# Selective scan in two token halves: PSUM ring, products with B on GpSimd, one y bank pair at a time

### Which function is being tuned?

```python
x = x + tanh(g_xattn[0]) * attention_layer(layernorm(x), ctx)
x = x + tanh(g_ffn[0]) * ternary_ffn(layernorm(x))        # silu(gate) * up, 704 wide
x = x + tanh(g_xattn[1]) * ssm(ctx, layernorm(x))         # the scan
x = x + tanh(g_ffn[1]) * product_key_experts(layernorm(x))
```

```python
def step(state, xs):
    d_t, B_t, C_t, u_t = xs
    dA = jnp.exp(d_t[..., None] * A)
    state = state * dA + (d_t * u_t)[..., None] * B_t[:, None, :]
    y_t = jnp.einsum('ben,bn->be', state, C_t)
    return (state, y_t)
y = y + D[None, :, None] * u
y = y * jax.nn.silu(z)          # z is the layernorm of x after two layers
```

### Which lines change?

The tokens are scanned in two halves of 512 (two batches each), for every state and channel group: 64 units of 512 tokens instead of 32 of 1024, 16 in each stage. ScalarE writes the decays into a ring of three PSUM banks, VectorE scans there in place and multiplies with C from there. GpSimd makes the products with B, both channel groups at once, in a ring of four states, with 4 rows of B and of C in flight. The sum y uses two PSUM banks; after the first half ScalarE copies it to SBUF. To restart the recurrence at the start of each batch, delta is set to 1e27 there (and A kept at most -1e-24), so that the decay is 0. In the FFN, ScalarE's scaled copy of the gate goes; VectorE reads the gate from PSUM in its place. The loops over stages are unrolled, and the order of work within a stage is new. The turned tiles of stages 1 to 3 go through the PSUM bank of the attention products.

```diff
...
-NPB = DS // B
+HB = B // 2
+HT = HB * S
+NPB = DS // HB
 UNITS = NPB * NC
-SLOTS = 4
+BANKS = 3
+STATES = 4
+SLOTS = 8
...
-        dA = arena[:, 0:4 * T].rearrange("p (s t) -> p s t", s=SLOTS)
-        dBu = arena[:, 4 * T:8 * T].rearrange("p (s t) -> p s t", s=SLOTS)
-        hs = arena[:, 8 * T:10 * T].rearrange("p (s t) -> p s t", s=2)
+        y_half = arena[:, 0:T].rearrange("p (b l e) -> p b l e", b=HB, l=TB)
+        dBu = arena[:, 4 * T:8 * T].rearrange("p (s c t) -> p s c t", s=STATES, c=NC)
         hc = arena[:, 10 * T:14 * T].rearrange("p (s t) -> p s t", s=SLOTS)
-        bbc = arena[:, 14 * T:16 * T].rearrange("p (s t) -> p s t", s=2)
-        cbc = arena[:, 16 * T:18 * T].rearrange("p (s t) -> p s t", s=2)
+        bbc = arena[:, 14 * T:16 * T].rearrange("p (s t) -> p s t", s=STATES)
+        cbc = arena[:, 16 * T:18 * T].rearrange("p (s t) -> p s t", s=STATES)
...
-        yT_ps = ps[:, 0:4, :].rearrange("p b (l e) -> p b l e", l=TB)
+        yT_ps = ps[:, 0:HB, :].rearrange("p b (l e) -> p b l e", l=TB)
+        h_ps = ps[:, HB:HB + BANKS, :]
...
+            def spread_b(g):
+                half, state, slot = g // DS, g % DS, g % STATES
+                if g >= STATES:
+
+                    sp.wait_ge(dbu_ready, g - STATES + 1)
+                sp.dma_start(bbc[:, slot, :], scratch[state:state + 1, half * HT:half * HT + HT].broadcast_to([P, HT]))\
+                    .then_inc(b_loaded[slot], 16)
+
+            def spread_c(g):
+                half, state, slot = g // DS, g % DS, g % STATES
+                if g >= STATES:
+
+                    sp.wait_ge(hc_ready, (g - STATES + 1) * NC)
+                sp.dma_start(cbc[:, slot, :], scratch[DS + state:DS + state + 1, half * HT:half * HT + HT].broadcast_to([P, HT]))\
+                    .then_inc(c_loaded[slot], 16)
+
+            sp.wait_ge(xd_stored, 32)
+            for g in range(2):
+                spread_b(g)
+            for g in range(2 * DS):
+                if g + 2 < 2 * DS:
+                    spread_b(g + 2)
+                spread_c(g)
...
+            def times_b(g):
+                half, slot = g // DS, g % STATES
+                pool.wait_ge(b_loaded[slot], 16 * (g // STATES + 1))
+                if g >= STATES:
+
+                    pool.wait_ge(scanned, (g - STATES + 1) * NC)
+                pool.tensor_tensor(dBu[:, slot], du[:, :, half * HT:half * HT + HT],
+                                   bbc[:, slot, :].unsqueeze(1).to_broadcast([P, NC, HT]), ALU.mult).then_inc(dbu_ready, 1)
+
+            pool.wait_ge(du_ready, NC)
+            for g in range(STATES):
+                times_b(g)
+            for b in range(B):
+                for n in range(NPB):
+                    if n == NPB - 2 and b < B - 1:
+                        power((b + 1) * TB, TB, b * 2 + 3)
+                    if b * NPB + n + STATES < 2 * DS:
+                        times_b(b * NPB + n + STATES)
+                power(b * TB, TB, b * 2 + (4 if b < B - 1 else 3))
...
+            def decay(b, k):
+                g = b * UNITS + k
+                half, state, c = g // (DS * NC), g // NC % DS, g % NC
+                if g >= BANKS:
+
+                    act.wait_ge(hc_ready, g - BANKS + 1)
+                act.activation(h_ps[:, g % BANKS, :], delta[:, c, half * HT:half * HT + HT], ACT.Exp,
+                               scale=A[:, c * DS + state:c * DS + state + 1]).then_inc(da_ready, 1)
+
+            def gate(b, i):
+
+                m, s = chunk(i), i % 2
+                act.wait_ge(gu_ps, b * NI + i + 1)
+                if i >= 2:
+
+                    act.wait_ge(hdn_ready, b * NI + i - 1)
+                act.activation(th[0:m, s, :], ps[0:m, 6 + s, 0:S], ACT.Tanh, scale=half_gs[0:m, i:i + 1])\
+                    .then_inc(gate_act, 1)
+
+            def save_y():
+                act.wait_ge(y_added, HB * UNITS)
+                for i in range(HB):
+                    act.copy(y_half[:, i], yT_ps[:, i]).then_inc(y_saved, 1)
+
+            for b in range(B):
+                more = b < B - 1
+                decay(b, 0)
+                if b:
                     gate_x(b - 1, b * 2 + 2)
+                decay(b, 1)
                 if more:
                     normed(xl, (b + 1) * TB, 1, xl_ready)
-                gate(1)
-                decay(3)
-                decay(4)
-                gate(2)
+                decay(b, 2)
+                if b == HB:
+                    save_y()
+                gate(b, 0)
+                decay(b, 3)
                 if more:
                     copy_qk(b + 1)
-                if not first:
+                gate(b, 1)
+                decay(b, 4)
+                gate(b, 2)
+                decay(b, 5)
+                if more:
+                    softmax_exp(b + 1)
+                gate(b, 3)
+                decay(b, 6)
+                if more:
+                    copy_xlT(b + 1)
+                decay(b, 7)
+                gate(b, 4)
+                decay(b, 8)
+                if more:
+                    normalise(b + 1)
+                gate(b, 5)
+                decay(b, 9)
+                if more:
+                    copy_attT(b + 1)
+                decay(b, 10)
+                decay(b, 11)
+                decay(b, 12)
+                if b:
                     copy_zT(b - 1)
-                gate(3)
-                decay(5)
-                decay(6)
-                gate(4)
-                decay(7)
-                if more:
-                    softmax_exp(b + 1)
-                    copy_xlT(b + 1)
-                gate(5)
-                if more:
-                    normalise(b + 1)
-                    copy_attT(b + 1)
+                decay(b, 13)
+                if more:
                     normed(xl, (b + 1) * TB, b * 2 + 3, xl2_ready)
+                decay(b, 14)
+                if more:
                     copy_x2T(b + 1)
-
-            merged(0, True, first=True)
-            with act.Fori(1, B - 1) as b:
-                merged(b, True)
-            merged(B - 1, False)
+                decay(b, 15)
...
+            for c in range(NC):
+                softplus(c)
+                dve.memset(delta[:, c, 0:T:S], FAR).then_inc(far_ready, 1)
...
-                def times_b(k):
-                    state, c = k // NC, k % NC
-
-                    dve.wait_ge(b_loaded[state % 2], b * (NPB // 2 * 16) + 16 * (state // 2 + 1))
-                    dve.tensor_tensor(dBu[:, k % SLOTS, :], du[:, c, :], bbc[:, state % 2, :], ALU.mult)\
-                       .then_inc(dbu_ready, 1)
-
-                def scan(k):
-                    dve.wait_ge(da_ready, b * UNITS + k + 1)
-                    dve.wait_ge(dbu_ready, b * UNITS + k + 1)
-                    if k >= 2:
-
-                        dve.wait_ge(hc_ready, b * UNITS + k - 1)
-                    dve.tensor_tensor_scan(hs[:, k % 2, :], dA[:, k % SLOTS, :], dBu[:, k % SLOTS, :], 0.0,
-                                           ALU.mult, ALU.add).then_inc(scanned, 1)
-
-                def times_c(k):
-                    state = k // NC
-                    dve.wait_ge(c_loaded[state % 2], b * (NPB // 2 * 16) + 16 * (state // 2 + 1))
-
-                    dve.wait_ge(scanned, b * UNITS + SLOTS + k + 1)
-
-                    dve.wait_ge(y_added, b * UNITS + k + 1)
-                    dve.tensor_tensor(hc[:, k % SLOTS, :], hs[:, k % 2, :], cbc[:, state % 2, :], ALU.mult)\
-                       .then_inc(hc_ready, 1)
...
+            def scan(b, k):
+                g = b * UNITS + k
+                dve.wait_ge(da_ready, g + 1)
+                dve.wait_ge(dbu_ready, g // NC + 1)
+                dve.tensor_tensor_scan(h_ps[:, g % BANKS, :], h_ps[:, g % BANKS, :], dBu[:, g // NC % STATES, g % NC, :], 0.0,
+                                       ALU.mult, ALU.add).then_inc(scanned, 1)
+
+            def times_c(b, k):
+                g = b * UNITS + k
+                state = g // NC
+                dve.wait_ge(c_loaded[state % STATES], 16 * (state // STATES + 1))
+
+                dve.wait_ge(scanned, g + 1)
+                if g >= SLOTS:
+
+                    dve.wait_ge(y_added, g - SLOTS + 1)
+                dve.tensor_tensor(hc[:, g % SLOTS, :], h_ps[:, g % BANKS, :], cbc[:, state % STATES, :], ALU.mult)\
+                   .then_inc(hc_ready, 1)
+
+            def hidden(b, i):
+                m, s = chunk(i), i % 2
+                dve.wait_ge(gate_act, b * NI + i + 1)
+                dve.scalar_tensor_tensor(ga[0:m, s, :], th[0:m, s, :], 1.0, ps[0:m, 6 + s, 0:S], ALU.add, ALU.mult)\
+                   .then_inc(ga_scaled, 1)
+                dve.wait_ge(ga_scaled, b * NI + i + 1)
+                dve.scalar_tensor_tensor(hdn[0:m, i, :], ps[0:m, 6 + s, S:2 * S], both_s[0:m, i:i + 1], ga[0:m, s, :],
+                                         ALU.mult, ALU.mult).then_inc(hdn_ready, 1)
+
+            def x2(b):
+                feed.begin(b)
```

(302 more changed lines are left out.)

56 lines of the change are left out of this document (13 added, 43 removed).

### What did one profiled run look like?

How to read it: one execution, slowest core, us unless ns; L and a number is a source line. 1 busy time by engine, 2 the same in 40 slices (tenths; PEclk the granted TensorE clock), 3 DMA queues, 4 the chain that set the end, 5 groups by cost and what they waited for, 6 DMA issues and landing times. The chain is left out here.

```text
span 448.0 us, 6431 instructions
## 1 busy us (share of the span) xinstructions
PE 341.5 (76%) x2216; PEld 276.3 (62%) x2216; DVE 347.6 (78%) x770; ACT 148.2 (33%) x248; POOL 32.2 (7%) x43
## 2 busy tenths in 40 slices
PE   4674746497777977397649069897996999999897
PEld 1213635375656755276537058786895888988786
DVE  4924899987999799989998438884994889498720
ACT  2448664308531465117400324321131114211200
POOL 5040100011000200011000160000000000000000
PEclk9655989879885988798878659999997999999989
DMA  7597012222222042302210000101021020102100
GB/s 193 186 361 280 3 47 94 94 95 89 99 94 95 0 144 94 108 30 94 95 47 0 0 0 2 37 1 37 0 60 37 0 60 0 35 0 59 30 9 23
DMA packets 16437, 30.58 MB, mean 68 GB/s; under 512 B 2568, under 2 KB 10848, under 8 KB 16160
## 3 DMA queue, kind: packets, MB, share of 16 engines
q1 hardware_dynamic: 12720, 25.11, 17.3%
q10 hardware_dynamic: 3456, 5.04, 3.3%
q0 software_dynamic: 240, 0.16, 0.2%
HBM read 25.97 MB, written 1.18 MB: 61 GB/s over the span
## 5 line engine op out<-in xcount | busy, mean ns | idle before, releaser
L703 DVE TENSOR_TENSOR_SCAN sb_arena<-sb_arena 128x1024 f32<-128x1024 f32 x32 | 73.0, 2282 | 0.0
L1042 PE MATMUL ps<-sb_ident,sb_arena 128*128 128x128 f32 x256 | 41.6, 317 | 27.1 <-DVE sb_arena L713 27.1
L1163 PE MATMUL ps<-sb_e_up,sb_arena 128*128 128x256 f32 x256 | 57.1, 382 | 0.8 <-DVE sb_arena L810 0.8
L1042 PEld LDWEIGHTS ps<-sb_ident,sb_arena 128*128 128x128 f32 x256 | 35.2, 165 | 34.0 <-DVE sb_arena L713 29.9
L1143 PE MATMUL ps<-sb_arena,sb_e_down 128*128 128x256 f32 x256 | 56.0, 379 | 0.1
L1163 PEld LDWEIGHTS ps<-sb_e_up,sb_arena 128*128 128x128 f32 x256 | 48.1, 190 | 7.9 <-DVE sb_arena L810 1.0
L1143 PEld LDWEIGHTS ps<-sb_arena,sb_e_down 128*128 128x128 f32 x256 | 48.6, 190 | 6.9 <-ACT sb_du L540 0.3
L1053 PE MATMUL ps<-sb_x2T,sb_gate_w 128*128 128x256 f32 (+1 forms) x96 | 29.7, 437 | 28.2 <-DVE sb_hdn L722 27.5
L810 DVE TENSOR_TENSOR sb_arena<-sb_arena,ps 128x2048 f32<-128x2048 f32 x8 | 18.3, 2286 | 30.4 <-PE ps L1155 30.4
L713 DVE TENSOR_TENSOR sb_arena<-sb_arena 128x1024 f32<-128x1024 f32 x32 | 38.9, 1217 | 0.4
L694 DVE TENSOR_TENSOR sb_arena<-sb_du,sb_arena 128x1024 f32<-128x1024 f32 x32 | 38.2, 1205 | 1.1 <-issue 0.8
(11 more groups left out here) (139 smaller groups left out, 477.2 us busy)
## 6 DMA issues: line engine op xcount, KB each, us to landing
sb_arena<-bc_scratch SPq DMA_DIRECT2D x32, 512.0 KB, 3.9
sb_arena<-sb_arena SPq DMA_DIRECT2D x32, 96.0 KB, 2.2
sb_e_down<-e_downT ACTq DMA_DIRECT2D x1, 2048.0 KB, 10.7
sb_e_up<-e_up ACTq DMA_DIRECT2D x1, 2048.0 KB, 19.4
sb_x<-x SPq DMA_DIRECT2D x1, 1024.0 KB, 8.3
out<-sb_delta SPq DMA_DIRECT2D x8, 128.0 KB, 1.7
sb_gate_w<-gate_wT SPq DMA_DIRECT2D x1, 704.0 KB, 7.6
sb_up_w<-up_wT SPq DMA_DIRECT2D x1, 704.0 KB, 8.7
```

The lines of the kernel that those rows point to most:

```text
L703: dve.tensor_tensor_scan(hs[:, k % 2, :], dA[:, k % SLOTS, :], dBu[:, k % SLOTS, :], 0.0, ALU.mult, ALU.add).then_inc(scanned, 1)
L1042: last = pe.matmul(yT_ps[:, t // TB, t % TB, c * P:c * P + P], hc[:, k % SLOTS, t * P:t * P + P], ident[:, :], is_transpose=True, start=Fa ...
L1163: last = pe.matmul(out_ps[s], GT[:, r, s * P:s * P + P], e_up[:, r, :], start=(r == 0), stop=(r == ROWS - 1))
```

### How fast was the old version?

| what | value |
|---|---|
| time, median of 3 runs | 450.25 us (447.92 to 450.93) |
| profiled execution | 449.55 us, its span 448.0 us |
| busy in the span | TensorE 341.5 us, VectorE 347.6, ScalarE 148.2, GpSimd 32.2 |
| first scan starts, last scan starts | 58.0 us, 239.1 us |
| mean granted TensorE clock | 0.870 of full speed |

### Did it help?

Change in run time: -5.1%.

| | time, median | ratio to before (95% interval) | profiled span |
|---|---|---|---|
| before | 450.27 us (447.92 to 450.93) | | 448.0 us |
| changed | 427.26 us (425.77 to 427.98) | 0.9494 (0.945 to 0.9537) | 424.0 us |

Both medians are of four runs; the ratios take only runs within 1.5% of the quickest of the same kernel, and those of the experiments are against 13 further runs of the kernel before, with a median of 449.16 us.

A forecast was written before the change was run, and what follows sets the result against it. The prediction took VectorE as the limit of the four scan stages, busy 44.0 of 46.5 us in the second. Its terms, -24 + 12 + 2.5 - 8, gave about -17 us, hence 433 us, range 421 to 447 us.

The forecast's parts named there:

- what stays on VectorE at its undisturbed length: Scan stages: 64 scans of about 1.22 us each, 78 us against 73.0, and 64 products with C 44 us against 38.9.
- VectorE's work shrinks by 24 us: Scan stages: 38.2 us of products with B leave VectorE; shorter, more numerous instructions return part, leaving about 24 us less.
- The gate read from PSUM: VectorE's gate, read from PSUM, was to add some 1.5 us.
- The gaps between a scan and its product with C: Each product with C stands right behind its scan: 64 short gaps on VectorE, estimated at 0.04 us, 2.5 us.
- VectorE idles about 4 us at each of three stage borders: GpSimd's layernorm power queues behind a product awaiting the stage's last scan; 12 us in all, with some waits for gates.
- The first scan waits 2.5 us for GpSimd's first product: At the start of the scan stages, VectorE's first scan waits 2.5 us for GpSimd's first product with B.
- The waits for the FFN sum and for silu(z) go: FFN sum's wait for TensorE and most of the 5.3 us after the last stage for silu(z) vanish, 8 us together.
- The way to the other side: TensorE falls behind, VectorE stalls about 1 us at five or six places per stage; 456 us, slower by over 1% 0.07.

### Why was the prediction right, and where its terms were off?

The forecast was 433 us (421 to 447) for a kernel that measured 450.3 us before and 427.3 us after: right in direction and within the range, 5.7 us short in size.

**The main cause is the products with B that left VectorE, and they could leave without harm only because the ring of decays and states lies in PSUM.** VectorE was busy 44.0 of the 46.5 us of a scan stage, so what leaves it leaves the span. Three runs show that neither part does it alone. The changed kernel with only the products put back on VectorE took 446.3 us (ratio to before 0.996, interval 0.991 to 1.000). The old kernel with only the products moved to GpSimd, all operands in SBUF, took 467.3 us (1.041). The changed kernel with only the ring moved from PSUM to SBUF took 470.2 us (1.045). Both together take 427.3 us. In the two slow ones the scans and products with C grew by 48 and 44 us: a product with C of 1.22 us took 2.86 us where a GpSimd product of 2.39 us was under way, and went on only when that was done. With the ring in PSUM a scan took 1.222 us (1.212 to 1.232 in all 64) and a product with C 0.686 us (0.672 to 0.693), GpSimd's product 2.357 us (2.347 to 2.367 in all 32), and none was held up.

This is the step that the forecast took without a reason. It priced what stays on VectorE at its undisturbed length and never said why it should keep that length beside a running GpSimd product; neither the place of the ring nor two SBUF inputs stands in it, as a condition or as a rival. The same sum would have served the kernel with the ring in SBUF, which took 470.2 us. That the premise held is the merit of the change and, for the forecast, luck.

The Trainium skill, in SBUF — State Buffer, section "Who interferes with whom", has this as a rule: a VectorE instruction with two SBUF inputs contends with a GpSimd instruction that reads SBUF, for a lock that one holds at a time, the order of issue decides which of the two blocks, and a VectorE instruction with at most one SBUF input, outside the two-port modes, does not contend. The traces agree on all three counts, with 2.86 us against 1.22 us for the two-input case and 0.686 us for the one-input case.

The steps of the forecast:

- *VectorE's work shrinks by 24 us, as 38.2 us of products leave and shorter instructions cost more in sum.* Right in kind, close in size. Scans went from 73.0 to 78.2 us and products with C from 38.9 to 43.9, as summed. The gate read from PSUM was to cost 1.5 us and cost nothing (0.409 us each, before 0.418). The gaps between a scan and its product with C were put at 2.5 us and measured 2.6. Busy time fell by 28.1 us, and with the gaps the gain is 25.5.
- *VectorE idles about 4 us at each of three stage borders, because GpSimd's power stands behind a product that waits for the last scan.* Right in mechanism, somewhat too large: 2.54 us at each, 7.6 in all, and with 2.5 us of waits for gates 10.1 us, where the forecast had 12 for both. The changed kernel's timeline:

```profile
95.00 2.35 POOL L348 TENSOR_TENSOR sb_arena<-sb_du,sb_arena 128x1024 f32<-128x1024 f32 x1 [3.89 <-DVE ps L720]
...
97.31 0.70 POOL L320 TENSOR_TENSOR sb_rstd<-sb_veps,sb_minus_half 128x2 f32<-128x2 f32 x1
98.08 0.20 POOL L323 TENSOR_TENSOR sb_shift<-sb_minus_mean,sb_rstd 128x2 f32<-128x2 f32 x1
98.40 1.09 ACT L387 ACTIVATE sb_xdbl<-sb_x,sb_shift,sb_rstd 128x256 f32<-128x256 f32 x2 [5.88 <-POOL sb_shift L323]
99.40 0.67 ACT L487 ACTIVATE ps<-sb_delta,sb_A 128x512 f32<-128x512 f32 x1
...
100.10 1.23 DVE L720 TENSOR_TENSOR_SCAN ps<-ps,sb_arena 128x512 f32<-128x512 f32 x1 [2.54 <-ACT ps L487]
```

  Each row starts when the one above ends: product, power, shift, two normalised tiles, decay, scan. The power took 0.70 us here, and the sum had 1.5 us, read from a power of the kernel before that began at 148.51 and took 1.52 us. VectorE's product with C, with two SBUF inputs, was under way then:

```profile
148.25 1.23 DVE L713 TENSOR_TENSOR sb_arena<-sb_arena 128x1024 f32<-128x1024 f32 x1
```

  It ends at 149.48, and the power 0.55 us later. So the 1.52 us are no price of a power but the interference above, already in sight in the kernel before: with the ring in SBUF the powers at the borders took 1.61 us, in the changed kernel 0.70. With the power moved ahead of that product the kernel took 420.4 us against 427.3, and the three waits were gone from its trace, which shows the cause.
- *The first scan waits 2.5 us for GpSimd's first product.* Measured 2.4 us. It costs nothing against the kernel before, where VectorE made two products of its own ahead of the first scan.
- *The waits for the FFN sum and for silu(z) go, 8 us in all.* Right, a little small. The waits of VectorE for the FFN sum were 5.8 us and are gone; that for silu(z) fell from 5.3 us to 1.4. That is 9.7 us.
- *The way to the other side, that TensorE falls behind and the short ring stalls VectorE at five or six places in every stage,* happened once, in the last stage, for 3.7 us that the sum did not have:

```profile
207.99 8.11 PE L1068 MATMUL ps<-sb_down_w,sb_hdn 128*128 128x256 f32 x24
...
217.16 0.59 ACT L479 COPY sb_u<-ps 128x512 f32<-128x512 f32 x1 [7.49 <-PE ps L958]
217.65 1.92 ACT L487 ACTIVATE ps<-sb_delta,sb_A 128x512 f32<-128x512 f32 x3
...
218.38 1.23 DVE L720 TENSOR_TENSOR_SCAN ps<-ps,sb_arena 128x512 f32<-128x512 f32 x1 [3.66 <-ACT ps L487]
```

  ScalarE's copy of the turned tile stands ahead of that decay, and TensorE turns the tile only behind 24 matmuls of the FFN sum, which took 8.1 us there. That this stage stalls and the others don't may be because it has no attention work on VectorE to cover them; no run isolates it. Outside the borders and this place no scan waited for a decay.
- *Not in the forecast:* VectorE's wait for the softplus input in the front was 10.1 us in the kernel before and 7.3 in the changed one; but it was 9.8 us with the products put back, 9.5 with the ring in SBUF and 6.8 with the power moved, which share the front of the change, and 7.0 in the old kernel with only the products moved, which has the old front. So these 2.8 us of the profiled difference of 24.0 us are scatter of the front and no gain of the change.

The forecast's sum was -24 + 12 + 2.5 - 8 = -17.5 us. With what was measured it is -25.5 + 7.6 (borders) + 2.5 (gates) + 3.7 (last stage) + 2.4 - 9.7 = -19.0 us; the front's 2.8 us come on top, and 2.2 us of the 24.0 are left over, in short waits that no row here assigns. No term is off by more than 2 us: the borders with their gates cost 10.1 us and not 12, the saved waits were 9.7 us and not 8, the work shrank by 25.5 us and not 24. These errors all have one sign, and the 3.7 us of the last stage, which the sum lacked, hid part of them.

The other part of the change, halving the units, the new order and the pass that ScalarE no longer makes, was worth at most 4 us, as the run with the products put back has it. In the trace of the changed kernel its 9.7 us of saved waits stand beside 10.2 us for twice as many scans and products with C, each half as long.

### What carries over to other kernels?

Before work moves from VectorE to GpSimd, count the SBUF inputs of what stays on VectorE: if the busy ones read two, put one of them in PSUM first, or the move can cost more than it saves (here 467 us against 450). Then look at the order in GpSimd's own queue: a short instruction on the critical path behind a prefetch that waits for a slot was worth about 7 us here (427.3 to 420.4 us).

### What did the runs show of the hardware?

- In the old kernel with only the products with B moved, a VectorE product of 128x1024 with two SBUF inputs stood still for the rest of a GpSimd product that reads two SBUF tiles: 2.85 us as the median instead of 1.22 us. It works the other way too: GpSimd's longest product took 4.33 us there, with 2.39 as the median, and in the kernel before a power of 0.70 us took 1.52 us beside a product of VectorE. GpSimd takes 2.36 us for a product that takes VectorE 1.21 us. The Trainium skill, in GPSIMD Engine Reference, section "Engine selection", calls GpSimd about two times slower on elementwise work with two inputs, and this ratio of 1.96 agrees.
- The decay's ScalarE activation into PSUM took 0.687 us for 512 elements, against 0.718 us with the ring in SBUF.
- On VectorE an independent instruction started some 0.09 us before the recorded end of the one ahead (a scan from 128.64 for 1.22 us, the next at 129.77), a dependent one 0.09 us after it (a scan from 126.85 for 1.22 us, the next at 128.16). A 1.21 us product slipped between a scan and its dependent product therefore added about 1.0 us.
